# Behind the last attention unit: x's transposes before the down product, the attention projection last, its operands made by GpSimd

## The diff under test

In the last eight steps TensorE issues x's two transposes ahead of the three parts of the down product, the subtraction `x_rest` behind them, and the attention projection last. The projection then waits until the low part of x's transposes of the same step has been copied out of their common bank. ScalarE copies x's high and low parts before it makes h's steps. In steps 72 to 75 GpSimd does the product of the raw attention output with the inverse sums and the low part, beside the high part that it did already; VectorE leaves these two instructions out (it still makes the low part of tile 59, in step 72).

```diff
--- before.py
+++ after.py
@@ -186,7 +186,7 @@
             
             "vec_xs": ["lo"], "vec_qk": ["qk"], "vec_v": ["v"], "rot_s": ["rot_s"], "ssq": ["ssq"],
             "vec_norm": ["norm"],
-            "vec_sums": ["recip"], "vec_c0": ["onT", "lo"], "pool_c0": ["hi"], "vec_wo": ["hi", "lo"], "pool_hc": ["copy"], "vec_wc": ["copy"],
+            "vec_sums": ["recip"], "c0": ["onT", "lo"], "pool_c0": ["hi"], "vec_wo": ["hi", "lo"], "pool_hc": ["copy"], "vec_wc": ["copy"],
             "vec_c1": ["y", "stats", "aggr"],
             "vec_xn": ["norm"], "vec_xq": QUANT, "vec_xqT": ["lo"],
             "vec_gate": ["s0", "h0", "s1", "h1"],
@@ -258,6 +258,17 @@
                     .rearrange("p (h s d) -> p h s d", s=4, d=HD)[:, :, slots, :]
                 eng.tensor_tensor(dst, qkn[:, heads, :][:, :, None, :].broadcast_to([P, H, 2, HD]),
                                   high_slots(t)[:, which, :, :, :], ALU.subtract).then_inc(S["lo"], 1)
+
+        def attention_product(eng, t):
+
+            eng.wait_ge(d_oraw, 16 * N_ORAW * (t + 1))
+            eng.tensor_tensor(oraw[:], oraw[:], osum[:], ALU.mult).then_inc(S["c0"], 1)
+
+        def attention_rest(eng, t):
+
+            wait(eng, "pool_c0", "hi", t)
+            wait(eng, "pe_c1", "attn_out", t - 1)
+            eng.tensor_tensor(onT_lo[:], oraw[:], onT_hi[:], ALU.subtract).then_inc(S["c0"], 1)
 
         def rotate_cosine(eng, t):
 
@@ -358,7 +369,7 @@
                         transpose(t)
                 t = item(u, C0)
                 if t is not None:
-                    wait(sp, "vec_c0", "lo", t - 1)
+                    wait(sp, "c0", "lo", t - 1)
                     if t % QT == 0:
                         for i in range(2):
                             sp.wait_ge(d_rsum[i], 16 * (QT // 2) * (t // QT + 1))
@@ -506,10 +517,10 @@
             def attention_projection(t):
                 if t is None:
                     return
-                wait(pe, "vec_c0", "lo", t)
+                wait(pe, "c0", "lo", t)
                 wait(pe, "vec_gate", "s1", min(t - 2, TAIL - C2 - 1))
                 if tail_unit(t, C1):
-                    wait_x_low(pe, t - 2)
+                    wait_x_low(pe, min(t - 1, TILES - 1))
                 if t == 0:
                     wait(pe, "vec_wd", "b", DC - 1)
                     wait(pe, "vec_wo", "lo", 0)
@@ -520,7 +531,7 @@
                 if t is None:
                     return
                 wait(pe, "vec_xq", "out", t)
-                wait(pe, "vec_c1", "y", min(t + 1, TILES - 1))
+                wait(pe, "vec_c1", "y", t if tail_unit(t, CQ) else min(t + 1, TILES - 1))
                 transposes(BB, x_v, range(DC), tail_unit(t, CQ)).then_inc(S["pe_xT"], 1)
 
             def qk_projection(t, t3):
@@ -589,12 +600,12 @@
                     gate(t2, 1)
                     up(t2, 1)
                     h_rest(t3)
+                    x_transposes(tq)
                     down(t3, 0)
                     down(t3, 1)
                     down(t3, 2)
+                    x_rest(tq)
                     attention_projection(t1)
-                    x_transposes(tq)
-                    x_rest(tq)
                     continue
                 for m in range(KB // 2):
                     if a is not None and u < C2:
@@ -779,9 +790,9 @@
                     steps_of(tq, x_v[:], x_e[:], "vec_xq", "act_xe")
                     tanh(t2, 1)
                     h_low(t3)
-                    steps_of(t2, h_v[:], h_e[:], "vec_hq", "act_he")
                     xq_high(tq)
                     xq_low(tq)
+                    steps_of(t2, h_v[:], h_e[:], "vec_hq", "act_he")
                     continue
                 if u == ATTN:
                     qk_high(item(u, 2))
@@ -913,15 +924,12 @@
             def divide(t):
                 if t is None:
                     return
-                dve.wait_ge(d_oraw, 16 * N_ORAW * (t + 1))
-                dve.tensor_tensor(oraw[:], oraw[:], osum[:], ALU.mult).then_inc(S["vec_c0"], 1)
+                attention_product(dve, t)
 
             def attention_low(t):
                 if t is None:
                     return
-                wait(dve, "pool_c0", "hi", t)
-                wait(dve, "pe_c1", "attn_out", t - 1)
-                dve.tensor_tensor(onT_lo[:], oraw[:], onT_hi[:], ALU.subtract).then_inc(S["vec_c0"], 1)
+                attention_rest(dve, t)
 
             def attention_residual(t, *part):
                 if t is None:
@@ -1096,7 +1104,8 @@
                     if u == TAIL:
                         ffn_residual(t4, 0, 1, 2)
                     first_norm(tq)
-                    attention_low(t1)
+                    if u == TAIL:
+                        attention_low(t1)
                     quantize_x1(tq, 0, 1, 2, 3)
                     gated(t2, 0, 0)
                     gated(t2, 0, 1)
@@ -1116,7 +1125,6 @@
                     attention_residual(t1, 2)
                     quantize_h(t2, 5, 6)
                     second_norm(t3)
-                    divide(t0)
                     continue
                 if u > ATTN:
                     squared_norms(tb)
@@ -1196,7 +1204,7 @@
             def attention_high(t):
                 if t is None:
                     return
-                wait(pool, "vec_c0", "onT", t)
+                wait(pool, "c0", "onT", t)
                 wait(pool, "pe_c1", "attn_out", t - 1)
                 pool.tensor_copy(onT_hi[:], oraw[:]).then_inc(S["pool_c0"], 1)
 
@@ -1238,7 +1246,11 @@
                     inverse_deviation(t1, *first, 0)
                     inverse_deviation(t1, *first, 1)
                     bias_x(tx)
-                    attention_high(item(u, C0))
+                    t0 = item(u, C0)
+                    if t0 is not None:
+                        attention_product(pool, t0)
+                        attention_high(t0)
+                        attention_rest(pool, t0)
                     continue
                 if u < ATTN:
                     inverse_norms(ta)
```

## The computation

```python
def _L0_attn_ref(tokens, qkv_w, qkv_b, out_w, out_b):      # tokens (8, 1024, 256), 16 heads of 16
    qkv = tokens @ qkv_w.T + qkv_b
    ...
    q = _rotate(q, sin, cos)
    k = _rotate(k, sin, cos)
    q = q / jnp.maximum(jnp.linalg.norm(q, axis=-1, keepdims=True), EPS)
    k = k / jnp.maximum(jnp.linalg.norm(k, axis=-1, keepdims=True), EPS)
    scores = jnp.einsum('bhqd,bhkd->bhqk', q, k) * SCALE
    attn = jax.nn.softmax(scores, axis=-1)
    out = jnp.einsum('bhqk,bhkd->bhqd', attn, v)
    out = jnp.transpose(out, (0, 2, 1, 3)).reshape(batch, length, D)
    return out @ out_w.T + out_b

def _L0_ffn_ref(x, w_gate, w_up, w_down):                  # I = 704; fp4_linear quantizes x and w in blocks of 16
    gate = fp4_linear(x, w_gate)
    y = fp4_linear(x, w_up)
    h = jax.nn.silu(gate) * y
    return fp4_linear(h, w_down)

x = _layernorm(x + _L0_attn_ref(x, ...), axis=-1)
x = _layernorm(x + _L0_ffn_ref(x, ...), axis=-1)
```

## The kernel as it stood

| | before |
|---|---|
| time, median of 3 runs | 1605.86 us (1599.98 to 1607.25) |
| the profiled execution's own time | 1603.49 us |
| its span | 1601.7 us |
| TensorE, matmul busy | 1497.1 us (93%) |
| VectorE busy | 1235.8 us (77%) |
| ScalarE busy | 1332.0 us (83%) |
| GpSimd busy | 905.3 us (57%) |
| first gate product of the last eight steps starts at | 1494.21 us |

### Its profile

One profiled execution on the slowest core, in us unless ns is written; L12 is line 12 of the kernel. 1 busy time (PEld: TensorE's weight loads), 2 busy tenths in 40 slices (PEclk: granted clock), 3 DMA queues, 4 the chain that ended last, 5 costly groups with the idle time before them and its releaser, 6 DMA issues.

```text
span 1601.7 us, 30756 instructions
## 1 busy us (share of the span) xinstructions
PE 1497.1 (93%) x10548; PEld 808.2 (50%) x10548; DVE 1235.8 (77%) x2757; ACT 1332.0 (83%) x1773; POOL 905.3 (57%) x807
## 2 busy tenths in 40 slices
PE   4678889999999999999999999999999999999876
PEld 3322234554555555555555555555555555555576
DVE  6765677788788878878888888878888887666895
ACT  2479789998989899898989998998989999899432
POOL 6745456656765666656765666666665664111232
PEclk9999999999999999999999999999999999999998
DMA  3322221222223222222223222222223222111110
GB/s 105 76 57 61 74 62 53 71 67 67 60 66 74 67 61 62 71 67 65 57 71 72 70 58 64 71 67 64 58 71 67 74 55 58 42 41 41 48 30 14
DMA packets 235243, 99.27 MB, mean 62 GB/s; under 512 B 158544, under 2 KB 226256, under 8 KB 235088
## 3 DMA queue, kind: packets, MB, share of 16 engines
q1 hardware_dynamic: 234656, 96.45, 23.9%
q10 hardware_dynamic: 432, 0.85, 0.2%
HBM read 38.01 MB, written 25.69 MB: 40 GB/s over the span
## 4 chain that ended last, share of the span: by engine, by line
PE 68%; ACT 12%; DVE 9%; issue 8%; SPq 1%; DMA 1%; POOL 1%; ACTq 0%; POOLq 0%; DVEq 0%
PE bank L428 29%; PE pv L420 20%; PE scores L405 13%; ACT prob L671 9%; PE bank L438 3%; DVE rot_c L903 1%; DVE x_v L834 1%; PE scores L428 1%; ACT xT_hi L679 1%; ACT qk L697 1%; DVE xT_lo L858 1%; DMA osum<-inverse_sums 1%; DVE h L839 1%; PE bank L435 1%; ACT rot_s L686 0%
## 5 line engine op out<-in xcount | busy, mean ns | idle before, releaser
L671 ACT ACTIVATE prob<-scores 128x1024 f32<-128x1024 f32 x1024 | 994.4, 1026 | 98.9 <-PE scores L405 94.7
L420 PE MATMUL pv<-prob,vbuf 128*32 128x512 f32 x4096 | 502.9, 604 | 0.0
L405 PE MATMUL scores<-qT,kT 64*128 64x512 f16 x2048 | 333.4, 386 | 31.0 <-ACT prob L671 29.2
L1193 POOL TENSOR_TENSOR rnorm<-ssqc,mhalf 128x32 f32<-128x32 f32 x64 | 355.2, 5550 | 5.4
L1220 POOL TENSOR_TENSOR ve<-mv,epsb 128x1 f32<-128x1 f32 x128 | 59.9, 468 | 406.1 <-DVE mv L942 314.3
L405 PEld LDWEIGHTS scores<-qT,kT 64*128 64x128 f16 x2048 | 81.1, 93 | 357.1 <-ACT prob L671 247.8
L420 PEld LDWEIGHTS pv<-prob,vbuf 128*32 128x32 f32 x4096 | 104.6, 109 | 247.7 <-issue 245.4
L259 POOL TENSOR_TENSOR qk<-rot_c,qk 128x512 f16<-128x512 f32 x112 | 131.2, 1193 | 153.5 <-ACT qk L697 153.5
L428 PE MATMUL bank<-wgu_hi,xqT_hi 128*128 128x352 f32 x456 | 168.4, 369 | 0.0
L428 PE MATMUL bank<-wgu_hi,xqT_lo 128*128 128x352 f32 x456 | 147.1, 323 | 0.0
L428 PE MATMUL bank<-wgu_lo,xqT_hi 128*128 128x352 f32 x456 | 147.0, 322 | 0.0
(11 more groups left out here) (122 smaller groups left out, 2909.1 us busy)
## 6 DMA issues: line engine op xcount, KB each, us to landing
attn_outT<-osb SPq DMA_DIRECT2D x64, 256.0 KB, 2.0
xT_s<-in_xT SPq DMA_DIRECT2D x64, 128.0 KB, 2.2
oraw<-attn_outT SPq DMA_DIRECT2D x128, 64.0 KB
osum<-inverse_sums SPq DMA_DIRECT2D x128, 64.0 KB
xb<-in_x SPq DMA_DIRECT2D x64, 128.0 KB, 2.6
out<-y SPq DMA_DIRECT2D x64, 128.0 KB, 2.4
h<-in_gate_up_w SPq DMA_DIRECT2D x11, 128.0 KB, 2.1
kT<-qk SPq DMA_TRANSPOSE x64, 3.1
```

The lines of the kernel that those rows point to most:

```text
L405: last = pe.matmul(scores[:, p, ab, :], kT[rows, k_pair + p, j * P:(j + 1) * P], qT[rows, q_pair + p, :], start=True, stop=True, tile_posi ...
L420: last = pe.matmul(pv[r:r + 2 * HD, :], values, prob[:, (a * KB + j) % 3, hh, :], start=j == 0, stop=j == KB - 1, tile_position=(0, r))
L671: act.activation(prob[:, (a * KB + j) % 3, 2 * p:2 * p + 2, :], scores[:, p, :, :], ACT.Exp, scale=SM_SCALE).then_inc(S["act_exp"], 1)
L1193: pool.tensor_tensor(rnorm[:, t % 2, :], ssqc[:], mhalf[:].broadcast_to([P, 2 * H]), ALU.pow)\
```

## A guess before measuring

The last eight steps were taken as bound by a ring, no engine full. Steps 73 to 76 add 1.6 us, step 77 gives 2 back, a shorter last chain a little: 1 us less, 1605 us, range 1598 to 1610.

## Measured

About level: a run takes 0.46% more time than it did.

The changed kernel takes 1611.47 us (median of 11 runs, 1607.14 to 1613.93), the kernel before 1604.18 us (11 runs beside it, 1599.81 to 1607.25). The ratio is 1.0046, with a 95% interval of 1.0034 to 1.0059: 0.46% slower, above the range that was given (1598 to 1610). The profiled execution took 1613.52 us, its span is 1611.7 us against 1601.7 before, and the mean granted clock is 0.986 against 0.989.

The account below looks back on a forecast made before the run.

Parts of the forecast that it names:

- The ring: Last eight steps, about 105 us of 1602: no engine full; VectorE quantizes h, TensorE transposes and multiplies, VectorE takes over again.
- the copy 1.7 us later: GpSimd's two more passes over 128x256, 0.87 us each, stand ahead of its copy of h's last columns, ending 1.7 us later.
- VectorE's gain: VectorE relieved of 0.42 + 0.42 us and a 0.29 us wait, 1.1 us a step in four steps, mostly spent waiting.
- in steps 73 to 76 the ring grows by about 0.4 us each: Net of VectorE's relief against waits for the projection's result and GpSimd's late copy: +1.6 us over the four steps.
- Step 77 and its 2 us: Step 77, with no projection and no extra GpSimd work left, gives back 2 us through the earlier gate product.
- The strongest way to a slower end: GpSimd's passes run 1.2 us each, late copy costs 1.5 us in each of four steps: 1612 us at most; slower 0.04.

## Looking back

### Why the prediction was wrong

The prediction was 1605 us, no change; the kernel took 1611.47 us against 1604.18, 0.46% slower.

**The main cause.** In steps 73 to 76, behind the last attention unit, the change makes TensorE wait twice with only h's first transposes between: 1.70 us for h, and 2.26 us (3.62 in step 73) for GpSimd's copy of h's last columns, which now stands behind the product and the low part of the attention (0.77 + 0.87 us). Behind these waits the granted TensorE clock is 0.50, so h's second transposes and the second gate and up products, all on the path, run at 1.2 GHz. A step takes 16.9 to 17.3 us instead of 13.5 to 15.2, and the four together 11.35 us more. Two runs split this. With extra matrix products in the waits and all else as changed, the clock stayed at 2.4 GHz, a step took 14.63 us, and the kernel was at 1.0005 of the time before instead of 1.0046: the low clock costs 2.3 us a step (1.15 in step 73), and 8.1 us in the four together (68.10 us against 60.04 from step 72 to 76). The other 3.3 us (60.04 against 56.75 before) are plain waiting, with whatever the extra products cost themselves. Part of the 2.3 us is the low clock lengthening its own wait: the down product and the projection end later, and GpSimd's chain, with the copy at its end, starts 5.20 us behind h's reduction instead of 4.25. With the copy ahead of the attention's work on GpSimd, a step took 13.15 us and the kernel 1595.67 us against 1601.88, so without the late copy nothing of the loss is left.

**The ring was seen rightly, its clock was not.** The prediction had the step bound by a ring of VectorE, TensorE and GpSimd, and the copy 1.7 us later by the two extra passes at 0.87 us each; they took 0.77 and 0.87. It charged 0.4 us a step for it, 1.6 us in four, since VectorE's gain is spent in waiting. With the waits filled and the clock undisturbed a step is 0.5 to 1.1 us above before, 3.3 us in four: the right kind of cost, at twice the size. The step that failed is "in steps 73 to 76 the ring grows by about 0.4 us each", which measured 11.35 us in four instead of 1.6: the sum had no term for the clock. The products behind the wait were taken at the length of before, 0.16 us from one to the next, and they had 0.29. The profile before had the warning in it: in four of its steps the first gate and up products ran at about half the clock behind a row of short waits (in one of them 3.4 us at a granted clock of 0.57), and the prediction left it out of the sum. The Trainium skill (TensorE: Matmul & The Clock Gate, Part 1: The HAM clock gate) describes such a gate with two levels, low after idleness and high while the array is busy; the granted clocks of 0.50 and 1.00 and the run with filled waits agree with it.

**Half of the change does not show it.** With TensorE's and ScalarE's new order alone the kernel took 1600.88 us, ratio 0.9991; with GpSimd's work alone 1601.74 us, ratio 1.0007. In steps 74 to 76 the order alone lets TensorE stand 1.70 us for h and then 0.67 us for the copy; the GpSimd work alone lets it stand 1.35 us or less for the copy, with no wait for h ahead of it. In both the second products kept 2.4 GHz. The order gathers TensorE's idle time in front of h's transposes, and GpSimd's passes lengthen the next wait; in these steps only both together bring the low clock to the second products. Step 73 is the exception that bears this out: with the order alone a transfer made the copy late, TensorE stood 1.70 and 2.10 us, and the second products had the low clock (0.59). A sum of two separately priced parts, as the prediction made it, can't find this.

**Step 77 and its 2 us.** The prediction gave 2 us back in the step without a projection, by the earlier transposes of x. This held: the distance of the last two quantizations of h, those of steps 77 and 78, fell from 12.39 to 10.50 us, in the changed kernel as with the order alone. Most of it was lost again at the very end in the profiled executions: the last down product ran at 1.2 GHz, 4.01 us instead of 2.41, after the change, with the order alone and with the copy ahead, but not before, with GpSimd's work alone or with the waits filled. What decides it there was not tried.

**The strongest way to a slower end** was named as GpSimd's passes at 1.2 us each and a copy that costs 1.5 us in each of four steps, 1612 us at most. The size came close to what was measured, by luck and for the wrong reason: the passes were not slower than assumed, 0.77 and 0.87 us.

**What stays open.** The distances of the steps come from one trace of each kernel. What decides the clock exactly was not found: in the kernel before the same waits of 1.12, 0.47 and 0.47 us stand ahead of the first gate product in steps 75 and 76, and the products had a granted clock of 0.57 in one and 1.00 in the other. The step with filled waits is still longer than with the copy ahead (14.63 against 13.15 us), which is the plain waiting for the copy at full clock; how much of it is GpSimd's late copy and how much the later start of its chain (4.25 against 3.98 us behind h's reduction) was not separated.

### What to carry to other kernels

Before work is moved to an idle engine, look at what stands behind it in that engine's order: a copy of 0.2 us on which TensorE hangs should be issued ahead of 2.8 us of work that nobody waits for until the next step; here that was worth 0.9% of the changed kernel's time. Where a change gathers TensorE's idle time, price the products behind it at both levels of the clock, and test for it by filling the wait with products whose results are thrown away. Two parts of a change that are each free may not be free together, so when both lengthen neighbouring waits they are to be tried together as well as apart.

### What the runs showed of the hardware

- TensorE went to 1.2 GHz after waits of 1.70 and 2.26 us with 1.16 us of transposes between, and after 1.70 and 2.10 us; it did not after 1.70 and 0.67 us in the same places, nor after 1.35 us alone. The products behind had 0.29 us from one to the next instead of 0.16.
- The waits just ahead do not settle the level: behind the same three waits of 1.12, 0.47 and 0.47 us the granted clock was 0.57 in one step of the kernel before and 1.00 in the next.
- Fourteen extra products in the waits, 3.6 us of TensorE's time a step, made the kernel about 0.4% faster than the same kernel without them (ratio 1.0005 against 1.0046).
- On 128x256 in float32 GpSimd took 0.77 us for a product and 0.87 us for a difference rounded to fp32r, VectorE 0.42 us for either.
